# Two banks for the dense sums, one bank for the attention's two products

## The edit

Each Dense object gets two banks for its sums, used by turns (5 and 3 in layer 1, 5 and 2 in layer 2), and a block waits for the eviction of the block before the last. In layer 1 bank 3 was the attention's numerators. These now go to bank 2, after the denominators were read from it: step "den" makes the denominators, VectorE adds 1e-6 and takes reciprocals, and step "num", one later, makes the numerators and multiplies. "q3" comes one step later than before, and the steps of the chunks are spread over one step less. They lie three or four steps apart, so where they lie three apart, q3 of a chunk falls in the step of q1 of the next.

```diff
-                    ge(pe, self.out, b)
+                    ge(pe, self.out, b - 1)
...
-                            mm = nc.tensor.matmul(ps[q * BLK:(q + 1) * BLK, A_BANK, 0:D], A_b[:, hi, :], z_sb[:, hi, :],
+                            mm = nc.tensor.matmul(ps[q * BLK:(q + 1) * BLK, self.sum_banks[b % 2], 0:D], A_b[:, hi, :], z_sb[:, hi, :],
...
-                nc.scalar.copy(self.strip[b % 2][:, :], ps[:, A_BANK, 0:D]).then_inc(self.out, 1)
+                nc.scalar.copy(self.strip[b % 2][:, :], ps[:, self.sum_banks[b % 2], 0:D]).then_inc(self.out, 1)
...
-        d1 = Dense(0, l1s, [sb(f"A1_{k}", [P, NT, BLK], F32, l1s) for k in range(2)], (4,))
+        d1 = Dense(0, l1s, [sb(f"A1_{k}", [P, NT, BLK], F32, l1s) for k in range(2)], (5, 3), (4,))
...
-        q_step = [Q0 + i * (G0 - 3 - Q0) // (CHUNKS - 1) for i in range(CHUNKS)]
+        q_step = [Q0 + i * (G0 - 4 - Q0) // (CHUNKS - 1) for i in range(CHUNKS)]
...
             mix_a[s] = ("q1", i)
-            mix_a[s + 1] = ("q2", i)
-            mix_b[s + 2] = ("q3", i)
+            mix_a[s + 1] = ("den", i)
+            mix_a[s + 2] = ("num", i)
+            mix_b[s + 3] = ("q3", i)
...
-                    elif kind == "q2":
+                    elif kind == "den":
                         _, m, nj = q_rows(n)
                         size = m * nj
                         pe.wait_ge(s_qf, n + 1)
-                        for bank, w in ((3, kv_bd), (2, ks_bd)):
-                            for a in range(KH):
-                                mm = t.matmul(ps[:, bank, a * CH:a * CH + size], w[:, a, :], q_pos[:, a, 0:size],
-                                              start=True, stop=True)
+                        for a in range(KH):
+                            mm = t.matmul(ps[:, 2, a * CH:a * CH + size], ks_bd[:, a, :], q_pos[:, a, 0:size],
+                                          start=True, stop=True)
+                        mm.then_inc(s_de, 1)
+                    elif kind == "num":
+                        _, m, nj = q_rows(n)
+                        size = m * nj
+                        pe.wait_ge(s_rd, n + 1)
+                        for a in range(KH):
+                            mm = t.matmul(ps[:, 2, a * CH:a * CH + size], kv_bd[:, a, :], q_pos[:, a, 0:size],
+                                          start=True, stop=True)
                         mm.then_inc(s_o, 1)
...
-                    elif kind == "q2":
+                    elif kind == "den":
                         _, m, nj = q_rows(n)
                         size = m * nj
-                        two = lambda bank: halves(ps[:, bank, :])[:, :, 0:size]
+                        dve.wait_ge(s_de, n + 1)
+                        v.tensor_scalar(q_neg[:, :, 0:size], halves(ps[:, 2, :])[:, :, 0:size], 1e-6, None, ALU.add)
+                        dve.drain().then_inc(s_rd, 1)
+                        v.reciprocal(q_neg[:, :, 0:size], q_neg[:, :, 0:size])
+                        dve.drain()
+                    elif kind == "num":
+                        _, m, nj = q_rows(n)
+                        size = m * nj
                         dve.wait_ge(s_o, n + 1)
                         ge(dve, s_m, n)
-                        v.tensor_scalar(q_neg[:, :, 0:size], two(2), 1e-6, None, ALU.add)
-                        dve.drain()
-                        v.reciprocal(q_neg[:, :, 0:size], q_neg[:, :, 0:size])
-                        dve.drain()
-                        v.tensor_tensor(o_T[:, :, 0:size], two(3), q_neg[:, :, 0:size], ALU.mult).then_inc(s_on, 1)
+                        v.tensor_tensor(o_T[:, :, 0:size], halves(ps[:, 2, :])[:, :, 0:size], q_neg[:, :, 0:size], ALU.mult)\
+                         .then_inc(s_on, 1)
...
         d2 = Dense(1, l2s, [w2_mem[:, k * NT * BLK:(k + 1) * NT * BLK].rearrange("p (h n) -> p h n", n=BLK)
-                            for k in range(3)], (4, 3))
+                            for k in range(3)], (5, 2), (4, 3))
```

More of the change, by code:

```diff
@@ L1082, in add @@
                 last.then_inc(self.added, 1)
-        A_BANK = 5
         SIDE = P // BLK
@@ L1090, in gps_layer, with __init__ @@
         class Dense:
-            def __init__(self, layer, scope, A, fold_banks):
+            def __init__(self, layer, scope, A, sum_banks, fold_banks):
                 self.bufs = len(A)
+                self.sum_banks = sum_banks
                 self.A = A
@@ L1218, in gps_layer @@
         s_qf = sem("q_feature_ready")
+        s_de = sem("attention_sums_done")
+        s_rd = sem("attention_sums_read")
         s_o = sem("attention_done")
@@ L1231, in gps_layer @@
         Q0 = 1
-        q_step = [Q0 + i * (G0 - 3 - Q0) // (CHUNKS - 1) for i in range(CHUNKS)]
-        assert all(b - a >= 3 for a, b in zip(q_step, q_step[1:])) and q_step[-1] + 2 < G0
+        q_step = [Q0 + i * (G0 - 4 - Q0) // (CHUNKS - 1) for i in range(CHUNKS)]
+        assert all(b - a >= 3 for a, b in zip(q_step, q_step[1:])) and q_step[-1] + 3 < G0
         mix_a, mix_b = {}, {}
```

## The computation

```python
def _gcn_conv(x, src, dst, ew, W, b, n_nodes):
    xW = x @ W
    deg = segment_sum(ew, dst) + 1.0
    dinv = where(deg > 0, rsqrt(deg), 0.0)
    norm = dinv[src] * ew * dinv[dst]
    agg = segment_sum(norm[:, None] * xW[src], dst)
    agg = agg + (dinv * dinv)[:, None] * xW
    return agg + b
...
q = elu(x @ wq + bq) + 1.0        # 8 heads of 32
kv = einsum('blhd,blhe->bhde', k, v)
k_sum = sum(k, axis=1)
qkv = einsum('blhd,bhde->blhe', q, kv)
normalizer = einsum('blhd,bhd->blh', q, k_sum) + 1e-06
out = (qkv / normalizer[..., None]) @ wo + bo
...
x = x + gnn(layernorm(x)) + mix(layernorm(x))
x = x + ffn(layernorm(x))
```

## The kernel as it stood

| | |
|---|---|
| median of three (us) | 3404.41 (3396.85 to 3409.69) |
| profiled execution (us) | 3406.22 |
| its span (us) | 3404.3 |
| PE / DVE / ACT / POOL busy | 82% / 54% / 19% / 62% |
| layer 1, 600 to 1560 us: PE / DVE / POOL busy (us of 960), granted clock | 899.93 / 717.01 / 695.87, 0.99 |
| layer 2, 1900 to 2500 us: PE / DVE / POOL busy (us of 600), granted clock | 502.47 / 253.24 / 412.62, 0.88 |

### Its profile

The page is one execution under the profiler, slowest core; times in us unless marked ns, Lnnn a source line. Parts: engine busy times, 40 slices in busy tenths (PEclk is TensorE's granted clock), DMA queues, the critical chain, the costliest instruction groups (busy, mean ns, idle before and its releaser), DMA issues.

```text
span 3404.3 us, 65728 instructions
## 1 busy us (share of the span) xinstructions
PE 2805.8 (82%) x22862; PEld 1993.3 (59%) x22862; DVE 1834.4 (54%) x5596; ACT 662.9 (19%) x1709; POOL 2122.2 (62%) x2147
## 2 busy tenths in 40 slices
PE   3688999999999999999298788888887459999485
PEld 2645666666666666666165455555554248888374
DVE  7677777777777777777124443444434622233323
ACT  1322111211111111111000000000000024544143
POOL 1231777777677777766376776676676757777311
PEclk6698999999999999999699888888988679999788
DMA  4044555555545555555654555455554467777288
GB/s 132 13 150 139 174 188 180 183 176 181 173 158 184 185 177 176 177 176 173 208 199 161 192 192 174 164 194 187 171 183 156 132 198 259 239 259 243 96 282 291
DMA packets 301644, 619.41 MB, mean 182 GB/s; under 512 B 57987, under 2 KB 187734, under 8 KB 290564
## 3 DMA queue, kind: packets, MB, share of 16 engines
q1 hardware_dynamic: 199940, 339.93, 28.9%
q0 software_dynamic: 101376, 275.25, 26.2%
HBM read 462.54 MB, written 152.45 MB: 181 GB/s over the span
## 4 chain that ended last, share of the span: by engine, by line
PE 30%; issue 5%; DVE 5%; SPq 4%; DMA 2%; ACT 2%; POOL 2%; DVEq 2%; ACTq 0%; POOLq 0%
PE ps L1121 13%; PE ps L2068 5%; PE ps L1051 3%; PE ps L2078 3%; POOL rows L1034 2%; DMA rows<-result_base 1%; PE ps L2004 1%; PE ps L2051 1%; PE ps L2025 1%; ACT z_sb L2179 1%; ACT z_sb L2170 1%; PE ps L1144 1%; PE ps L1060 1%; SPq L1857 0%; SPq L1913 0%
## 5 line engine op out<-in xcount | busy, mean ns | idle before, releaser
L1034 POOL DMA_INDIRECT rows<-z_rows,srcT x1870 | 1843.9, 986 | 798.6 <-issue 550.5
L1121 PE MATMUL ps<-z_sb,ffn_w 128*64 128x256 f32 x4116 | 520.4, 402 | 78.3 <-DMA b_col<-in_L_ffn_b 56.4
L1121 PE MATMUL ps<-z_sb,A 128*64 128x256 f32 x4116 | 522.5, 389 | 16.2 <-ACT dense_strip L1129 15.5
L1080 DVE TENSOR_TENSOR aggT<-aggT,ps 128x64 f32 x680 | 150.7, 222 | 603.4 <-PE ps L1060 428.2
L1121 PEld LDWEIGHTS ps<-z_sb,ffn_w 128*64 128x64 f32 x4116 | 309.3, 144 | 261.4 <-issue 88.8
L1339 PE MATMUL ps<-pair_weighted_onehot,pair_src_onehot 128*128 128x98 f32 x2688 | 379.6, 287 | 71.4 <-DVEq L1499 70.8
L1339 PEld LDWEIGHTS ps<-pair_weighted_onehot,pair_src_onehot 128*128 128x128 f32 x2688 | 338.1, 196 | 164.8 <-DVEq L1499 105.7
L1121 PEld LDWEIGHTS ps<-z_sb,A 128*64 128x64 f32 x4116 | 281.6, 138 | 197.9 <-issue 83.6
L1497 DVE TENSOR_SCALAR pair_weighted_onehot<-iota_p,pair_key,pair_ew 128x98 f32<-128x98 f32 x1344 | 358.2, 346 | 0.0
L1051 PE MATMUL ps<-rows,S 128*32 128x256 f32 x3740 | 285.9, 419 | 84.4 <-issue 56.9
L1444 ACT COPY A<-ps 128x392 f32<-128x392 f32 x336 | 170.2, 506 | 838.4 <-PE ps L1339 838.4
(11 more groups left out here) (311 smaller groups left out, 2917.7 us busy)
## 6 DMA issues: line engine op xcount, KB each, us to landing
adjacency<-A SPq DMA_DIRECT2D x42, 1568.0 KB, 6.7
ffn_w<-adjacency SPq DMA_DIRECT2D x42, 1568.0 KB, 7.6
z_sb<-in_L_ffn_W SPq DMA_DIRECT2D x114, 512.0 KB
rows<-z_rows,srcT POOLq DMA_INDIRECT x1870
z_sb<-expert_rows SPq DMA_DIRECT2D x114, 129.0 KB, 3.9
rows<-expert_results SPq DMA_DIRECT2D x48, 256.0 KB, 5.1
gathered_own<-own_rows SPq DMA_DIRECT2D x28, 256.0 KB
z_rows<-z_sb SPq DMA_DIRECT2D x7, 896.0 KB, 4.3
```

Of the source, the lines that this page charges most:

```text
L1034: pool.indirect_dma_start(out=self.rows[:, s, t, :], out_offset=None, in_=self.z[:, :], in_offset=bass.IndirectOffsetOnAxis(ap=srcT[:, at: ...
L1080: nc.vector.tensor_tensor(at, at, strip[:, :, j, :], ALU.add)
L1121: mm = nc.tensor.matmul(ps[q * BLK:(q + 1) * BLK, A_BANK, 0:D], A_b[:, hi, :], z_sb[:, hi, :], start=(r == 0), stop=(hi + SIDE >= NT), til ...
```

## Measured

The edit hardly moved the run time (+0.35%).

The changed kernel took 3413.57 us (median of 14 runs, 3410.5 to 3422.87) against 3404.5 us of the kernel before (14 runs, 3393.06 to 3412.81). The ratio is 1.0035, 95% interval 1.0023 to 1.0047: slower by about 12 us (0.0035 x 3404.5). The profiled execution has a span of 3409.4 us.

A forecast was written before the change was run, and what follows sets the result against it. Layer 1 was taken as bound by TensorE, closely followed by GpSimd's gathers, and layer 2 by gathers. Gains of 12 + 7 + 2 = 21 us gave 3404 - 21 = 3383 us, range 3360 to 3404.

The forecast's parts named there:

- second bank in layer 1: Layer 1's dense sums: TensorE's wait for the previous block's eviction goes, about 15 us over the loop, 12 us counted.
- second bank in layer 2: Layer 2's dense sums: a 20.0 us wait goes but is mostly waited out again for gathers; 2 us gain.
- The attention's term: Layer 1's old q2 step: moving VectorE's multiplication and two of four products shortens one-hot waits; 17 us at best, 7 counted.
- The other side: Layer 1's joint step delays one-hots (32 us) and holds bank 6 longer (10 us): 3425 us; slower by over 0.5%, chance 0.09.

## Looking back

### Why the prediction was wrong

The forecast was 3383 us, from gains of 12 us (second bank in layer 1), 7 us (attention) and 2 us (second bank in layer 2); 3413.57 us were measured.

The main cause of the outcome: splitting the attention's denominators and numerators over two steps cost the kernel 52.5 us (3427.76 against 3375.22 us), and that is more than the second banks gave back. The two kernels differ in the split and in the output projection, which it moves a step later; that move by itself left the time at 0.9997 of that before. Some 32 us of the loss hang on where TensorE makes the numerators' products. Put back into the step of the reciprocal, with nothing else changed, layer 1's dense stage (first to last dense matmul) fell from 1321.4 to 1289.7 us, and the kernel from 1.0035 to 0.9918 times the time before. Two profiles of one and the same layer 1 program differ by 6.7 us.

- *The attention's term, a gain of 7 us: wrong in sign, and this step failed.* It said that VectorE's multiplication (0.69 us) stood ahead of the one-hots that TensorE waits for, so that moving it, together with two of four products, would shorten the wait. The multiplication cost nothing where it stood. From the end of the reciprocal to VectorE's next addition it was 1.35 us with it and 1.31 us without, in the median of 25 chunks each. VectorE loads two addresses into registers ahead of that addition; the load started 0.03 us after the multiplication and ran beside it, and the addition came 0.71 us after the load's end in all 25 chunks, with the multiplication and without. The products were worse than nothing to move. In that step VectorE, with a 3.35 us reciprocal, decides when TensorE goes on, so 0.86 us of TensorE's work there was free; in the next step it is paid for. In the reciprocal's step TensorE's wait for one-hots rose from 40.7 to 78.4 us, in the whole of the stage from 56.6 to 89.0 us.
- *A cost that the sum had no term for.* TensorE's clock fell behind the longer waits: the same 9884 matmuls of layer 1's stage took 1224.0 us where they had taken 1202.9. Waits for one-hots (+32.4 us), waits for evictions (-15.5) and matmul time (+21.1) make 38.0 us of the 39.3 that the stage lost. The granted clock was 0.96 from 600 to 1560 us, against 0.99. The Trainium skill, TensorE: Matmul & The Clock Gate, Part 1, says that a gate sets the clock to one of two levels by how busy the engine has been; the trace agrees, with a granted clock of 0.50, that is 1.2 GHz, from 750.69 to 752.70 us, right behind a wait of 3.28 us.
- *The second bank in layer 1, 12 us: near in size, and partly by luck.* With one bank put back the stage took 1332.3 us against 1321.4, so the bank gave 10.9 us. The 15.5 us of waits for the eviction went as forecast. But 10.5 of them came back as waits for one-hots, and 5.9 us of the gain are matmul time, which differs by as much between two profiles of one program.
- *The second bank in layer 2, 2 us: far too small.* Alone it took 29 to 42 us off the kernel (ratio 0.9895, 0.9876 to 0.9914), and 21.8 us off layer 2's dense stage (928.6 to 906.8 us). The argument was that GpSimd's gathers set the pace there, since GpSimd waited only 16.9 us for TensorE. The waits view had another row of GpSimd in the same stretch that was not counted: 73.4 us before the scatters, for slots that VectorE works out from TensorE's results. So GpSimd can be held up by TensorE by way of VectorE. That this wait fell to 54.1 us when TensorE lost its own fits this; no run tested that path by itself.
- *The other side, a heavier joint step of q and output projection at 42 us: the loss came, but not this way.* With the output projection moved a step and nothing else, the time was 0.9997 (0.9983 to 1.0011) of that before.

By ratios: layer 2's bank -1.05%, the split +1.56% (1.0051 - 0.9895), layer 1's bank -0.16% (1.0035 - 1.0051), together +0.35%. That the whole came out so near the time before is the chance of two large parts nearly cancelling.

What stays open is the rest of the 52.5 us beyond the numerators' place. With these products put back, TensorE's wait in the reciprocal's step was still 57.7 us against 40.7. Of these 17.0 us, 15.4 lie in six chunks in which VectorE's register load took 1.74 to 2.08 us in place of about 0.53, and why it did is not known. The split also puts the multiplication into a step of its own, and no run took that alone.

### What to carry to other kernels

Before moving work out of a step, ask which engine ends that step: work of an engine that waits there anyway can be free, and it gets a price in the step that it is moved to. An instruction in front of a wait isn't a cost for that reason alone; look at what follows it and whether the idle time behind it would be there without it. A wait that is removed may come back as the next one: here 10.5 of 15.5 us did. And when judging whether an engine sets the pace, add up all its waits in the stretch, also those that reach the suspected engine by way of a third.

### What the runs showed of the hardware that was not expected

In the eighth chunk a longer wait cost TensorE nearly twice. After 3.28 us of waiting, the eight products of a build took 2.03 us (granted clock 0.50; 1.13 us elsewhere in the same kernel), 22 gathered sums 2.78 us (1.50 at full clock) and twelve dense matmuls 2.46 us (1.52), about 3.1 us more than at full clock. In the kernel before, a wait of 2.39 us in the same chunk was followed by about 1.6 us of such loss (1.51, 2.74 and 1.52 us). With the numerators' products put back into the reciprocal's step the wait was 2.37 us, and the loss about 1.6 us again: 1.71 us for the eight products, at a granted clock of 0.62 in this window, and 2.54 us for the gathered sums.

```profile
743.60:745.30 1.70, 1.68 (x12) 1.51 (x15) 1.32 (x3) 0.00 (x0) 0.00 (x0) 0.62 1.04 437
```

The changed kernel from 750.69 us:

```profile
750.69:752.70 2.01, 2.01 (x12) 1.83 (x16) 1.65 (x4) 0.00 (x0) 0.00 (x0) 0.50 0.90 376
```

A register load of VectorE ran beside its multiplication (started 0.03 us after it), and the addition that needs the addresses came 0.71 us after the load's end. The load took about 0.53 us in most chunks, and 1.75 to 2.10 us in six of 25 of the changed kernel.

VectorE's reciprocal of 128 x 512 numbers took 3.35 us, 4.9 times the 0.69 us of an addition or multiplication of the same size. The Trainium skill, VectorE: DVE Perf Modes, "First, the fixed hardware budget", says that it divides by iteration, with a repeat count of 8; the trace shows the longer time, and less than eight times.
